# Five GpSimd passes of a Mamba and attention tower, each made as three of 394 columns

### What is the reference?

```python
delta = jax.nn.softplus(delta_raw @ w_dt.T + b_dt)
a_mat = -jnp.exp(a_log)
def step(h, inp):
    dt, bt, ct, xt = inp
    a_bar = jnp.exp(dt[:, :, None] * a_mat)
    h = a_bar * h + dt[:, :, None] * bt[:, None, :] * xt[:, :, None]
    y = jnp.einsum('bn,bdn->bd', ct, h) + d_param * xt
    return (h, y)
...
attn = jax.nn.softmax(jnp.einsum('bhqd,bhkd->bhqk', q, k) * scale, axis=-1)
out = jnp.einsum('bhqk,bhkd->bhqd', attn, v)
...
h = _layernorm(h + _L0_attn_ref(h, ...), axis=-1)
h = _layernorm(h + _L0_ffn_ref(h, ...), axis=-1)
```

### Which lines change?

Each of the five passes is made as a loop over the three chunks, in the same place of GpSimd's order; the last of the three instructions raises the semaphore that the one pass raised.

```diff
             def end(z, what):
                 if what == "on":
                     pool.wait_ge(attn_act, a_act.count(z, "er"))
-                    TT(flat(o), flat(o), flat(rinv), ALU.mult).then_inc(end_pool, z_pool.step("on"))
+                    for j in range(HC):
+                        last = TT(o[:, j, :], o[:, j, :], rinv[:, j, :], ALU.mult)
+                    last.then_inc(end_pool, z_pool.step("on"))
...
                 if what == "series":
                     pool.wait_ge(front_act, f_act.count(f, "square"))
                     apart(pool)
-                    TS(flat(dtx), flat(dtx), 1.0 / 3, 1.0 - 9.0 / 48, ALU.mult,
-                       ALU.add).then_inc(front_pool, f_pool.step("series"))
+                    for c in range(DC):
+                        last = TS(dtx[:, c, :], dtx[:, c, :], 1.0 / 3, 1.0 - 9.0 / 48, ALU.mult, ALU.add)
+                    last.then_inc(front_pool, f_pool.step("series"))
                 if what == "small":
                     pool.wait_ge(front_pool, f_pool.count(f, "series"))
                     if f.has(-1):
                         pool.wait_ge(s_dts, f.times(16, 0))
-                    TT(flat(dt), flat(dtx), flat(ex), ALU.mult).then_inc(front_pool, f_pool.step("small"))
+                    for c in range(DC):
+                        last = TT(dt[:, c, :], dtx[:, c, :], ex[:, c, :], ALU.mult)
+                    last.then_inc(front_pool, f_pool.step("small"))
                 if what == "dt":
                     pool.wait_ge(front_dve, f_dve.count(f, "chosen"))
                     pool.wait_ge(front_act, f_act.count(f, f"relu{DC - 1}"))
-                    TT(flat(dt), flat(dt), flat(cv), ALU.add).then_inc(front_pool, f_pool.step("dt"))
+                    for c in range(DC):
+                        last = TT(dt[:, c, :], dt[:, c, :], cv[:, c, :], ALU.add)
+                    last.then_inc(front_pool, f_pool.step("dt"))
                 if what == "dtx":
                     pool.wait_ge(front_pool, f_pool.count(f, "dt"))
-                    TT(flat(dtx), flat(dt), flat(xs[f.parity]), ALU.mult).then_inc(front_pool, f_pool.step("dtx"))
+                    for c in range(DC):
+                        last = TT(dtx[:, c, :], dt[:, c, :], xs[f.parity][:, c, :], ALU.mult)
+                    last.then_inc(front_pool, f_pool.step("dtx"))
```

### What did one profiled run look like?

The page is one execution under the profiler, slowest core; times in us unless marked ns, Lnnn a source line. Parts: engine busy times, 40 slices in busy tenths (PEclk is TensorE's granted clock), DMA queues, the critical chain, the costliest instruction groups (busy, mean ns, idle before and its releaser), DMA issues.

```text
span 3406.9 us, 55503 instructions
## 1 busy us (share of the span) xinstructions
PE 3163.0 (93%) x19904; PEld 1785.8 (52%) x19904; DVE 3115.9 (91%) x4571; ACT 2084.7 (61%) x3717; POOL 1732.0 (51%) x996
## 2 busy tenths in 40 slices
PE   4599999999999999999999999999999999999887
PEld 1255555555555555555555555555555555555545
DVE  2899999999999999999999999999999999999872
ACT  2556666666666666666666666666566666666542
POOL 1645555555555555545555555555555555555530
PEclk8799999999999999999999999999999999999988
DMA  3523333322343332343332233332233333233300
GB/s 118 141 73 84 105 98 105 107 79 71 100 112 91 107 92 71 86 112 92 111 102 71 80 105 102 101 107 81 72 97 112 91 107 96 73 88 91 88 3 8
DMA packets 175946, 309.11 MB, mean 91 GB/s; under 512 B 21212, under 2 KB 154428, under 8 KB 171580
## 3 DMA queue, kind: packets, MB, share of 16 engines
q1 hardware_dynamic: 172208, 303.29, 32.2%
q10 hardware_dynamic: 3468, 2.28, 0.2%
HBM read 242.51 MB, written 62.99 MB: 90 GB/s over the span
## 4 chain that ended last, share of the span: by engine, by line
PE 52%; DVE 33%; issue 8%; ACT 5%; POOL 1%; DMA 1%; ACTq 0%; SPq 0%; DVEq 0%; POOLq 0%
DVE u L858 18%; PE PS L1041 7%; PE PS L1154 7%; DVE u L851 7%; PE PS L1085 4%; PE PS L1143 4%; PE PS L1146 3%; PE PS L1144 3%; PE PS L1097 3%; DVE cv L879 2%; ACT PS L641 2%; PE PS L1050 2%; PE PS L1068 2%; PE PS L1075 2%; DVE mpad L983 2%
## 5 line engine op out<-in xcount | busy, mean ns | idle before, releaser
L555 POOL TENSOR_TENSOR u<-dtxr,Bb 128x788 f32<-128x788 f32 x768 | 1321.5, 1721 | 1159.8 <-DVE u L851 998.4
L858 DVE TENSOR_TENSOR_SCAN u<-PS,u 128x394 f32<-128x394 f32 x1536 | 1451.0, 964 | 52.5 <-ACT PS L641 41.3
L641 ACT ACTIVATE PS<-dtr,negA 128x392 f32<-128x392 f32 x1536 | 896.4, 588 | 376.2 <-DVE u L858 362.8
L1041 PE MATMUL PS<-u,sumR 128*64 128x394 f32 x3072 | 708.2, 528 | 114.6 <-DVE u L851 114.6
L851 DVE TENSOR_TENSOR u<-u,Cb 128x788 f32<-128x788 f32 x768 | 782.6, 1019 | 0.3 <-DMA Cb<-scr 0.2
L983 DVE TENSOR_REDUCE mpad<-PS 99x4 f32<-99x788 f32 x384 | 364.8, 971 | 56.0 <-PE PS L1154 52.0
L1041 PEld LDWEIGHTS PS<-u,sumR 128*64 128x64 f32 x3072 | 163.0, 136 | 403.5 <-issue 218.9
L770 ACT ACTIVATE region<-PS 99x788 f32<-99x788 f32 x384 | 315.5, 823 | 36.9 <-PE PS L1172 35.6
L1154 PE MATMUL PS<-kh,q 32*99 32x197 f32 x3072 | 301.8, 348 | 10.2 <-DVE mpad L983 6.3
L1154 PEld LDWEIGHTS PS<-kh,q 32*99 32x99 f32 x3072 | 201.6, 162 | 169.1 <-issue 87.4
L1172 PE MATMUL PS<-q,kh 32*99 32x197 f32 x3072 | 273.7, 351 | 7.4 <-ACT region L770 1.1
(11 more groups left out here) (131 smaller groups left out, 4397.0 us busy)
## 6 DMA issues: line engine op xcount, KB each, us to landing
Bb<-scr SPq DMA_DIRECT2D x256, 197.0 KB, 4.0
Cb<-scr SPq DMA_DIRECT2D x256, 197.0 KB, 4.6
dtr<-dts SPq DMA_DIRECT2D x192, 197.0 KB, 4.4
dtxr<-dxs SPq DMA_DIRECT2D x192, 197.0 KB, 4.3
region<-in_x_dram SPq DMA_DIRECT2D x32, 1176.0 KB, 5.2
dts<-dt SPq DMA_DIRECT2D x32, 591.0 KB, 3.0
dxs<-dtx SPq DMA_DIRECT2D x32, 591.0 KB, 3.5
hdump<-hT SPq DMA_DIRECT2D x32, 394.0 KB, 4.5
```

What stands on the lines that cost most here:

```text
L555: TT(u[k % NU][:], dtxr[:, g:g + 2, :], Bb[:, m:m + 1, :].to_broadcast([128, 2, T]), ALU.mult).then_inc(input_term, u_done.step(k))
L641: A(images(PS[:, EB + i, 0:T])[:, :, 1:], images(dtr[:, SR * c + h + i, :])[:, :, 1:], ACT.Exp, scale=negA[:, c, h + i, m:m + 1]).then_inc ...
L858: V.tensor_tensor_scan(u[k % NU][:, i, :], PS[:, EB + i, 0:T], u[k % NU][:, i, :], 0.0, ALU.mult, ALU.add).then_inc(scanned, h_done.step(( ...
L1041: last = MM(PS[SD * (h + i):SD * (h + i + 1), YB, 0:T], sumR[:], u[kk % NU][:, i, :], start=False, stop=(k % SPC == SPC - 1))
```

### How long did it take before?

| | |
|---|---|
| median of 3 runs | 3409.66 us (3402.01 to 3410.03) |
| the profiled execution's own time | 3409.89 us |
| its span | 3406.9 us |
| mean granted TensorE clock | 0.968 of full speed |
| TensorE matmul (PE) busy | 3163.0 us, 93% |
| VectorE (DVE) busy | 3115.9 us, 91% |
| ScalarE (ACT) busy | 2084.7 us, 61% |
| GpSimd (POOL) busy | 1732.0 us, 51%, 996 instructions |
| the chain that ended last | PE 52%, DVE 33%, issue 8%, ACT 5%, POOL 1%, DMA 1% |

### What did the forecast say?

GpSimd (51% busy) was taken not to bound the kernel, with TensorE busy 93% and VectorE 91%. Of at most 64 us more GpSimd work, 0 to 5 us would remain: 3411 us, range 3402 to 3422 us.

### Did it help?

Change in run time: +0.57%.

The changed kernel takes 3433.30 us (median of 11 runs, 3419.01 to 3439.20); the kernel before, run beside it 11 times, 3410.03 us. The ratio is 1.0057, with a 95% interval of 1.0038 to 1.0077: a small loss, about 20 us by the ratio (23 us by the medians), clear of the noise. The profiled execution has a span of 3432.7 us, against 3406.9 us before.

The account below looks back on a forecast made before the run.

Parts of the forecast that it names:

- The growth of the passes: GpSimd's five passes: each up to about 0.4 us longer in three pieces, at most 64 us over 32 pairs.
- The terms have slack: GpSimd's terms: one starting 0.4 us later finds slack; VectorE's scan waited for GpSimd only three times, 11 us.
- The logarithm takes up its delay: ScalarE's logarithm behind two passes: starts up to 0.8 us later, just taken up by 0.79 us before the scan.
- little of it should reach the end: End of the kernel: of at most 64 us more GpSimd work, only 0 to 5 us shows in the time.
- The named way to slower: Dearer pieces or no slack at the logarithm: 0.8 us per pair, 26 us, 3436 us; slower by over 0.3% had 0.15.

### Why the prediction of no change was wrong

**The main cause.** The kernel became about 20 us slower (ratio 1.0057, 1.0038 to 1.0077) because the longer passes ran into VectorE instructions and a ScalarE copy that had started just after them. The largest part is one instruction: in 30 of the 32 pairs a multiply by C on VectorE, which used to begin 0.27 us after the pass `small` had ended, now begins 0.53 us before its end and takes 1.36 us instead of 0.95. With `on` alone put back as one pass, this part was nearly alone, and the kernel lost 0.50 us per pair, 0.41 of it at the multiply. With all passes whole and a spare GpSimd pass of 0.69 us in front of `small`, it came back in full: 0.48 us per pair, ratio 1.0047 (1.0030 to 1.0063). With `series` alone put back as one pass, `small` ends 0.5 us earlier against the multiply, and the multiply was back at 0.95 us. The losses per pair come from one profiled execution of each kernel, against one of the kernel before.

**The second part is `on`.** With only `on` of the two put in pieces (`series` whole) the kernel lost 0.21 us per pair; with both whole, 0.03 us. In 13 of 32 pairs of the changed kernel `on` takes 3.68 us instead of 2.98, while the taps of the convolution (three VectorE instructions) run beside it, and ScalarE's copy waits for it (12.8 us in all, 0.1 us before). With `series` whole, 0.12 of the 0.21 us lie at the taps; what the copy's wait adds was not separated.

**What is left open.** Both parts together cost 0.97 us per pair, 0.26 us more than the sum of 0.50 and 0.21. By its size it fits seven pairs of the changed kernel, which take about 103.0 us each where the others take 101.3 to 102.0 (from the third pair on). In each of the seven, VectorE's statistics for the first layer norm wait 0.59 to 0.73 us for TensorE. The kernel before has no such wait between its second and its last pair, and the one with `on` whole has one. Why TensorE comes late there was not tested.

**The growth of the passes: right in size.** The forecast was up to about 0.4 us for each pass, 64 us in all, from a straight line through short and long passes. GpSimd's busy time grew by 58.3 us. That it comes so close is partly luck: the two-input passes grew less, from 2.69 to 2.97 us for `small`, the one-input pass `series` more, from 1.80 to 2.32 us, where much the same was forecast, and about 9 us are waits inside the 13 long passes of `on` (0.70 us each), which the line did not hold.

**The terms have slack: held.** VectorE's scan waited for GpSimd's terms 13.4 us in all, 11.1 us before, three times in both.

**The logarithm takes up its delay: held, within 0.1 us per pair.** ScalarE's logarithm, which waits for `small`, was forecast to start up to 0.8 us later and to lose nothing. It did start 0.80 us later against the multiply, and its wait grew from 59.5 to 85.0 us, by as much as the span, which made it look like the cause. But VectorE's scans waited only 1.7 us more for the decay that ScalarE makes behind it (41.3 us before, 43.0 after). With `on` whole the logarithm's wait was 85.4 us and the loss half as large. In one pair of the changed kernel that was read in the timeline, the decay ended 0.41 us before the scan that can use it, where the kernel before had 0.79 us; VectorE was itself held up by the multiply there, which left the decay more room. A wait that grows by exactly the loss need not be the loss.

**The failed step: "little of it should reach the end".** The prediction let at most 0 to 5 us of the passes' growth reach the end of the kernel, and made this sum from semaphore waits alone: who waits for GpSimd, and how much room is there. The cost that it left out is a stall without a semaphore. The multiply waits for no semaphore of `small`; it was stalled inside its own run, and its room was 0.27 us, against 0.80 us by which the end of `small` moved toward it. With `on` whole that stall alone made about 0.4 us per pair, some 12 us of the loss. The kernel before had such a stall already: 31 of its multiplies started 0.9 to 1.0 us into one of GpSimd's terms and took 1.51 to 1.66 us, against 0.95 for most others. The pass `on` was not looked at either: its copy on ScalarE began 0.61 us after its end in one pair of the kernel before, but only 0.03 us after it in 10 others, so that there the copy had to feel any growth of `on`.

**The named way to slower** had nearly the right size, 0.8 us in each of 32 pairs, at the wrong place, the logarithm. That the two sizes are close is chance.

### What carries over to other kernels?

A VectorE instruction with two SBUF inputs can be stalled by a GpSimd pass with no semaphore between them, and the stall is booked as a longer instruction: compare the mean of unchanged groups, not only the waits. Before lengthening work on an idle-looking engine, look in the timeline for what starts just after it ends on each other engine, in several pairs; the room there (here 0.27 us at `small`, and none at `on` in 10 pairs, where the copy began 0.03 us behind it) is the budget. Loss per pair, from one marker instruction in each pair, separates such costs better than medians that carry a start-up and a tail.

### What did the runs show of the hardware?

GpSimd and VectorE stall each other only for some instructions. In the changed kernel 30 multiplies (both inputs in SBUF) started during `small` and took 1.36 to 1.43 us; the 348 that overlapped no GpSimd pass took at most 0.98 us. Scans, with one input in PSUM, took 0.96 us on average when they overlapped a GpSimd pass by over 0.3 us (1295) and 0.97 us when they overlapped none of its instructions (138). The Trainium skill says so in "SBUF — State Buffer", section "Who interferes with whom": "A DVE instruction with two SBUF inputs contends with a GpSimd instruction that reads SBUF". These lengths agree. By the same page, section "SBUF: two separate sides", the one that starts first has the shared ports for its whole instruction and the other is blocked. The multiplies agree to about 0.1 us: those that started during `small` ended 0.84 us after its end, and an undisturbed one takes 0.95 us.

It also works the other way round: the first piece of `series`, which starts while a multiply runs, takes 1.14 us, the next two 0.53 us each (medians). The lengths of GpSimd's passes in a profile thus hold waits too.

Three pieces are not the same as one pass. In 10 pairs of the kernel before, with `on` whole, a tap that started during `on` was stretched to 0.93 to 0.97 us, and `on` kept its 2.69. In the 13 pairs with the long form in pieces, the first tap keeps its 0.62 us, the third piece takes 1.72 us instead of 1.02, and the second tap 1.27 us. That the first tap gets in at the seam between two pieces is a reading of these lengths and not shown: by the recorded starts the third piece began about 0.22 us before the tap. Read by the recorded starts, the page's rule of who comes first does not fit these 13 pairs; which of two instructions waited is told here by which one is longer.
